# Second cross layer with its division in pieces, a second buffer of masked queries and keys in pieces; the recurrent stage shared by three engines

**Profiler page.** How to read it: one execution, slowest core, us unless ns; L and a number is a source line. 1 busy time by engine, 2 the same in 40 slices (tenths; PEclk the granted TensorE clock), 3 DMA queues, 4 the chain that set the end, 5 groups by cost and what they waited for, 6 DMA issues and landing times. The chain is left out here.

```text
span 1665.3 us, 25832 instructions
## 1 busy us (share of the span) xinstructions
PE 1492.9 (90%) x9887; PEld 1108.7 (67%) x9887; DVE 1042.8 (63%) x1604; ACT 738.7 (44%) x986; POOL 508.7 (31%) x640
## 2 busy tenths in 40 slices
PE   7979999999999979799998879998998999983498
PEld 5768787877877658699996645555664554441397
DVE  5865657666663457566666987777767775037631
ACT  4535555554444335434441115555554556841120
POOL 1003534353557630000003005444444445820000
PEclk9989999999999989699998989999999999986699
DMA  4432433333333100132232222111212200000272
GB/s 166 153 107 81 128 121 121 111 117 96 96 112 86 32 28 1 51 102 92 85 101 76 84 93 77 54 50 52 76 53 76 74 29 1 2 26 0 101 229 86
DMA packets 68767, 134.25 MB, mean 81 GB/s; under 512 B 8962, under 2 KB 39220, under 8 KB 68660
## 3 DMA queue, kind: packets, MB, share of 16 engines
q1 hardware_dynamic: 68468, 132.74, 24.4%
q10 hardware_dynamic: 192, 0.05, 0.0%
HBM read 98.64 MB, written 17.30 MB: 70 GB/s over the span
## 5 line engine op out<-in xcount | busy, mean ns | idle before, releaser
L887 ACT ACTIVATE P<-score 128x1024 f32<-128x1024 f32 x256 | 255.2, 1023 | 171.2 <-PE score L1359 171.2
L667 POOL CAST st<-ef 32x512 fp32r<-32x512 f32 x384 | 234.0, 609 | 315.2 <-PE score L1359 270.6
L2023 DVE TENSOR_REDUCE mx<-bank 128x1 f32<-128x512 f32 x384 | 247.3, 686 | 102.4 <-PE bank L1374 100.9
L1359 PE MATMUL score<-qs,st 97*128 97x512 f32 x512 | 174.2, 430 | 5.1 <-DMA qs<-shift 3.9
L1896 DVE TENSOR_REDUCE mx<-bank 128x1 f32<-128x512 f32 x192 | 123.6, 685 | 74.8 <-PE bank L1174 66.0
L626 POOL TENSOR_TENSOR sum<-sum,P 128x512 f32<-128x512 f32 x82 | 108.4, 1322 | 184.3 <-ACT P L801 184.3
L801 ACT ACTIVATE P<-score 128x1024 f32<-128x1024 f32 x128 | 129.4, 1024 | 69.2 <-PE score L1160 66.9
L1374 PE MATMUL bank<-ef,qm 128*128 128x512 f32 x384 | 142.1, 431 | 19.0 <-DVE mx L2023 14.2
L1124 PE MATMUL bank<-w_split,c_hi 128*128 128x256 f32 x768 | 147.3, 292 | 0.6 <-ACT v L897 0.6
L1390 PE MATMUL bank<-P,v 128*17 128x256 f32 x2048 | 137.0, 388 | 0.0
L1359 PEld LDWEIGHTS score<-qs,st 97*128 97x128 f32 x512 | 84.7, 191 | 74.5 <-ACT P L887 33.2
(11 more groups left out here) (358 smaller groups left out, 2652.2 us busy)
## 6 DMA issues: line engine op xcount, KB each, us to landing
c_hi<-split_ctx SPq DMA_DIRECT2D x48, 512.0 KB, 3.3
c_lo<-split_ctx SPq DMA_DIRECT2D x48, 512.0 KB, 4.8
w<-k SPq DMA_DIRECT2D x128, 128.0 KB, 3.6
arena<-in_L_ffn_W SPq DMA_DIRECT2D x16, 1024.0 KB, 5.4
c_in<-in_ctx SPq DMA_DIRECT2D x16, 512.0 KB, 3.9
split_ctx<-c_hi SPq DMA_DIRECT2D x16, 512.0 KB, 3.6
split_ctx<-c_lo SPq DMA_DIRECT2D x16, 512.0 KB, 4.8
w1raw<-in_L_ffn_w SPq DMA_DIRECT2D x8, 1024.0 KB, 4.9
```

The costliest lines, as they stand in the source:

```text
L667: pool.tensor_copy(st1[32 * block:32 * block + 32, k, :], ef1[rows, g % ERING, part, :].bitcast(F32)).then_inc(a[f"st{k}"], 16)
L887: act.activation(P1[:, index % PRING, :], score[n % 2][:], ACT.Exp).then_inc(a["p"], 1)
L1359: last = mm(score[n % 2][:, 512 * j:512 * j + 512], st1[0:97, pair, 128 * k:128 * k + 128], qs1[0:97, u % 2, 2 * pair:2 * pair + 2, :], st ...
L2023: v.tensor_reduce(mx1[:, u % 2, i, n:n + 1], bank_of(a, g + 1, f"m{n}")[:], AX.X, ALU.max).then_inc(a["red"], 1)
```

**Timings so far.**

| what | us |
| --- | --- |
| median of 3 runs (lowest, highest) | 1664.59 (1664.46, 1668.33) |
| the profiled execution: its own time / its span | 1667.36 / 1665.3 |
| PE / DVE / ACT / POOL busy over the span | 1492.9 / 1042.8 / 738.7 / 508.7 |
| PE busy in 1180 to 1220, in 1260 to 1300 (40 us each) | 40.00, 32.62 |
| PE's granted clock in the same two stretches | 1.00, 0.96 |
| PE busy in 1140 to 1180; its granted clock | 35.66; 0.91 |
| POOL busy in 1060 to 1100 | 18.89 |
| 1005 to 1465: PE's maxima products wait for the VectorE reductions, in all (longest) | 14.2 (5.0), in 26 waits |
| 1005 to 1465: the reciprocals of `finish`, 128x512, x3 | 10.0 |

**Reference program.**

```python
def _L1_xattn_ref(query, key, value, ...):          # query [2,256,256], key = value = ctx_1024 [2,4096,256]
    Q, K, V = proj(query, wq, bq), proj(key, wk, bk), proj(value, wv, bv)   # 16 heads of 16
    energy = einsum('bhqd,bhkd->bhqk', Q, K) / sqrt(16)
    attn = softmax(energy, axis=-1)
    out = einsum('bhqk,bhkd->bhqd', attn, V)
    return out.transpose(0, 2, 1, 3).reshape(B, S, 256) @ wo.T + bo

def _L1_attn_ref(x, w, u, mix_k, mix_v, mix_r, Wk, Wv, Wr, Wo):
    x_prev = pad(x, ((0, 0), (1, 0), (0, 0)))[:, :-1]
    xk, xv, xr = (x_prev + mix * (x - x_prev) for mix in (mix_k, mix_v, mix_r))
    k, v, sr = xk @ Wk.T, xv @ Wv.T, sigmoid(xr @ Wr.T)
    # scan over t, carry (p, q, o) = (0, 0, -1e30), w_exp = -exp(w)
        no = maximum(o, u + k_t);  A = exp(o - no);  Bc = exp(u + k_t - no)
        out = (A * p + Bc * v_t) / (A * q + Bc)
        no2 = maximum(w_exp + o, k_t);  A2 = exp(w_exp + o - no2);  B2 = exp(k_t - no2)
        p, q, o = A2 * p + B2 * v_t, A2 * q + B2, no2
    return (sr * outs) @ Wo.T

x = x + _L1_xattn_ref(layernorm(x), ctx_1024, ctx_1024, ...)
x = x + _L1_attn_ref(layernorm(x), ...)
```

**Modification.** In the second cross layer the masked queries get a second buffer, in columns of the split weights that this layer doesn't use, and from unit 1 on GpSimd makes them, up to two units ahead. The division of a unit is spread over the next chunks' steps of the next unit: eight reciprocals of 64 columns, one between two reductions, then the products and the bias, one at a time. The last division in the stepped loop stays whole. The six products of each key projection are dealt to slots of a step (two behind the second score, four behind the fourth, or two and two and one place later), also in the first step of every second unit; mixtures move by up to one place. The recurrent block's weights are loaded, turned and copied in the last steps of the cross layer. Its mixing is `x * mix + (1 - mix) * x_prev`, the second term on ScalarE; keys and values are copied out by ScalarE; two differences and one product go to GpSimd; all is done for each half of the channels, and the last division for each half and batch. ScalarE ends four of the stages with a one-element square root.

```diff
+        qm1b = at("qm1b", 34816, [HPU1, 512], F32R)
+        def masked_queries1(u):
+            return qm1[:] if u % 2 == 0 else qm1b[:, :, 256:512]
+        def slots_of(t):
+            if t >= CHUNKS or t % (2 * NCH) == NCH:
+                return [()] * 8, (4, 6), 3
+            if t // NCH % 2 == 0:
+                return [(), (0, 1), (), (2, 3, 4, 5), (), (), (), ()], (4, 6), 3
+            return [(), (0, 1), (), (2, 3), (4, 5), (), (), ()], (5, 7), 4
 # GpSimd, cross1
+                def high_queries(u):
+                    b, half = unit_of(u)
+                    pool.wait_ge(set1["q"], 2 * b + half + 1)
+                    if u >= 2:
+                        pool.wait_ge(a["ms"], a.n("ms", 16 * NCH * (u - 1)))
+                        pool.wait_ge(a["ql"], a.n("ql", 8 * (u - 1)))
+                    for h in range(HPU1):
+                        pool.tensor_scalar(masked_queries1(u)[:, h, :], qT1[:, half, S * b:S * b + S], mask_16th[:, h:h + 1], None, ALU.mult).then_inc(a["qh"], 1)
                 queries(0)
+                high_queries(1)
                 for g in range(CHUNKS):
                     if g % NCH == 2 and g // NCH + 1 < UNITS:
                         queries(g // NCH + 1)
+                    if g % NCH == 4 and g // NCH + 2 < UNITS:
+                        high_queries(g // NCH + 2)
 # VectorE, cross1
+                def finish_part(u, part, h):
+                    if part == 1:
+                        last = v.reciprocal(den[:, 64 * h:64 * h + 64], den[:, 64 * h:64 * h + 64])
+                    if part == 2 and h % 4 == 1:
+                        v.tensor_tensor(out, out, den1[:, n, :], ALU.mult).then_inc(dve_chain, 1)
+                    if part == 3 and h % 4 == 1:
+                        last = v.tensor_scalar(oT1[:, k, S * b:S * b + S], oT1[:, k, S * b:S * b + S], bias[:, 4 + k:5 + k], None, ALU.add)
...
+                        if g > NCH and t < CHUNKS:
+                            finish_part(g // NCH - 1, g % NCH, h)
-                    if g > 0 and g % NCH == 0:
+                    if g > 0 and g % NCH == 0 and t > CHUNKS:
                         finish(g // NCH - 1)
-                    if i == 0 and 0 < t < CHUNKS:
-                        high_queries(u)
 # TensorE, cross1
-                        if i and t < CHUNKS:
-                            if n in (2, 3):
-                                keys(t, (n - 2,))
-                            if n in (5, 7) and u % 2 == 0:
+                        if t < CHUNKS:
+                            keys(t, slots_of(t)[0][n])
+                            if i and n in (5, 7) and u % 2 == 0:
                                 values(t, n // 2 - 2)
+                    if CHUNKS + 2 < t < CHUNKS + 7:
+                        n = t - CHUNKS - 3
...
+                                last = nc.tensor.transpose(bank[0][:, 256 * f + 128 * o:256 * f + 128 * o + 128], rw_nat[:, n, o, 128 * f:128 * f + 128], ident[:])
 # GpSimd, recurrent block
+                for m in range(2):
+                    pool.wait_ge(rw["s"], 3 * m + 3)
+                    pool.tensor_tensor(rw_A[:, m], rw_o[:, m, :, 0:S], rw_no[:, m], ALU.subtract).then_inc(rw["pa"], 1)
+                    pool.tensor_tensor(rw_Bc[:, m], rw_uk[:, m], rw_no[:, m], ALU.subtract).then_inc(rw["pa"], 1)
+                    pool.wait_ge(rw["ex"], 2 * m + 2)
+                    pool.wait_ge(rw["kv"], 5 + m)
+                    pool.tensor_tensor(rw_no[:, m], rw_Bc[:, m], rw_v[:, m], ALU.mult).then_inc(rw["pa"], 1)
 # ScalarE, recurrent block
+                for n in range(3):
+                    for f in range(2):
+                        act.activation(rw_y[:, n, f, :, 1:S], xt[:, f, :, 0:S - 1], ACT.Copy, scale=rw_rest[:, n, f:f + 1]).then_inc(rw["y"], 1)
+                for m in range(2):
+                    act.wait_ge(rw["pj"], m + 1)
+                    act.activation(rw_k[:, m]..., score[0][:, 512 * m:512 * m + 512], ACT.Copy).then_inc(rw["kv"], 1)
+                    act.activation(rw_uk[:, m]..., score[0][:, 512 * m:512 * m + 512], ACT.Identity, bias=rw_vec[:, 1, m:m + 1]).then_inc(rw["kv"], 1)
+                for m in range(2):
+                    act.wait_ge(rw["pj"], m + 3)
+                    act.activation(rw_v[:, m]..., score[1][:, 512 * m:512 * m + 512], ACT.Copy).then_inc(rw["kv"], 1)
+                for m in range(2):
+                    act.wait_ge(rw["s"], 3 * m + 4)
+                    act.activation(rw_A2[:, m], rw_A2[:, m], ACT.Exp)
+                    act.activation(rw_B2[:, m], rw_B2[:, m], ACT.Exp).then_inc(rw["ex"], 1)
+                    act.wait_ge(rw["pa"], 3 * m + 2)
+                    act.activation(rw_A[:, m], rw_A[:, m], ACT.Exp)
+                    act.activation(rw_Bc[:, m], rw_Bc[:, m], ACT.Exp).then_inc(rw["ex"], 1)
 # VectorE, recurrent block: mixing, then running_maxima(m) for both halves, states(m) for both halves, then
+                for b in range(B):
+                    for m in range(2):
+                        link(v.reciprocal(rw_den[:, m, b], rw_den[:, m, b]))
+                        link(v.tensor_tensor(rw_num[:, m, b], rw_num[:, m, b], rw_den[:, m, b], ALU.mult))
+                        dve.wait_ge(rw["kv"], 7 + m)
+                        v.tensor_tensor(rw_out[:, m, b], rw_num[:, m, b], rw_sr[:, m, b], ALU.mult).then_inc(rw["o"], 1)
 # ScalarE, ends of stages 1, 2, 4 and 5
+            act.activation(bias[0:1, 15:16], ones[0:1, 0:1], ACT.Sqrt)
             stage_end(act, 1)
```

More of the change, by code:

```diff
@@ L365, in hidden_bank @@
             return score[m // 2 % 2][:, 512 * (m % 2):512 * (m % 2) + 512]
[L367 to L377, removed]
+        rw = {k: sem("rw_" + k) for k in "w tr trc y mx pj kv s pa ex o out res".split()}
+        rw_vec = at("rw_vec", 51200, [5, 2])
+        rw_wexp = at("rw_wexp", 51216, [2])
+        rw_rest = at("rw_rest", 51224, [3, 2])
+        rw_nat = at("rw_nat", 40960, [4, 2, D])
+        rw_W = at("rw_W", 23168, [4, 2, D])
+        rw_y, rw_x = (at(f"rw_{k}", 3072 * n, [3, 2, B, S]) for n, k in enumerate("yx"))
+        rw_k, rw_v, rw_uk, rw_sr, rw_no, rw_A, rw_A2, rw_B2, rw_num, rw_den, rw_out = (
+            at(f"rw_{k}", 6144 + 1024 * n, [2, B, S]) for n, k in enumerate("k v uk sr no A A2 B2 num den out".split()))
+        rw_o, rw_p, rw_q = (at(f"rw_{k}", 17408 + 1032 * n, [2, B, S + 1]) for n, k in enumerate("o p q".split()))
+        rw_Bc = rw_uk
         SL = 2 * TOK
@@ L471, in weights1 @@
             def weights1():
+                for n, w in enumerate(("w", "u", "mix_k", "mix_v", "mix_r")):
+                    for f in range(2):
+                        sp.dma_start(rw_vec[:, n, f:f + 1], ins[f"L1_attn_{w}"][128 * f:128 * f + 128].rearrange("(p a) -> p a", a=1)).then_inc(rw["w"], 16)
                 for n, w in enumerate(("wq", "wk", "wv")):
@@ L493, in cross1 @@
                     load_split1(g)
+                    if g == LAG:
+                        sp.wait_ge(set1["wop"], 2)
+                        for n, w in enumerate(("Wk", "Wv", "Wr", "Wo")):
+                            sp.dma_start(rw_nat[:, n], ins[f"L1_attn_{w}"].rearrange("(o p) n -> p o n", p=128)).then_inc(rw["w"], 16)
             def attention_weights():
@@ L1043, in rwkv @@
-                act.activation(rw_A2[:], rw_A2[:], ACT.Exp)
-                act.activation(rw_B2[:], rw_B2[:], ACT.Exp).then_inc(rw["a2"], 1)
+                act.wait_ge(LN[4]["xT"], LN[4].n("xT", 2))
+                act.wait_ge(rw["mx"], 1)
+                act.wait_ge(rw["s"], 1)
+                xt = xnT.rearrange("p f (b t) -> p f b t", b=B)
+                for n in range(3):
+                    for f in range(2):
+                        act.activation(rw_y[:, n, f, :, 1:S], xt[:, f, :, 0:S - 1], ACT.Copy, scale=rw_rest[:, n, f:f + 1]).then_inc(rw["y"], 1)
@@ L1393, in mixture, with keys @@
                         last.then_inc(a["av"], 1)
-                def keys(g, parts=range(2)):
+                def keys(g, products=range(6)):
                     half, (hi, lo) = unit_of(g // NCH)[1], c1[g % 2]
                     cols = slice(128 * half, 128 * half + 128)
-                    for f in parts:
-                        if f == 0:
+                    for k in products:
+                        f, (w, c) = k // 3, ((wk_hi, hi), (wk_hi, lo), (wk_lo, hi))[k % 3]
+                        if k == 0:
                             pe.wait_ge(a[f"cr{g % 2}"], a.n(f"cr{g % 2}", 32 * (g // 2) + 32))
                             place_free(a, g, "k0")
-                        for w, c in ((wk_hi, hi), (wk_hi, lo), (wk_lo, hi)):
-                            last = mm(bank_of(a, g, "k0")[:], w[:, f, cols], c[:, f, :], start=(f == 0 and w is wk_hi and c is hi), stop=(f == 1 and w is wk_lo))
-                        if f == 1:
+                        last = mm(bank_of(a, g, "k0")[:], w[:, f, cols], c[:, f, :], start=(k == 0), stop=(k == 5))
+                        if k == 5:
                             last.then_inc(a["kp"], 1)
```

(83 more changed lines are left out.)

124 lines of the change are left out of this document (56 added, 68 removed).

**Estimate beforehand.** TensorE was taken to bound the second cross layer, one chain over all engines the recurrent block. Terms: 10 + 4 + 2 + 21 + 5 - 3 = 39 us, of which 35 taken: 1630 us, range 1619 to 1645.

**Effect.** The edit saved 2.4% of the run time.

The changed kernel takes 1628.64 us (median of 4 runs, 1623.32 to 1631.38) against 1665.11 us for the kernel before on the same chip: a ratio of 0.9756, 95% interval 0.973 to 0.9783, or 36.5 us less.

What follows compares the result with a forecast made beforehand.

Steps and rivals of the forecast that it cites:

- The divisions: Second cross layer: division in pieces of 64 columns fits between reductions; 10 us back, perhaps 4 us of lower clock.
- The dealt key products and small waits: Second cross layer: dealing out the key products and removing smaller waits may give 2 us.
- The masked queries: Second cross layer: masking moves off VectorE, where it already hid, so it gives little.
- The recurrent block: One chain over all engines, nothing overlapping; with the changes the block ends some 21 us earlier.
- The weights' turning off the chain: Recurrent block: turning of weights leaves the chain, from 1494.2 to the mixing at 1498.8, some 4.5 us.
- the earlier, halved projections: Recurrent block: mixing starts TensorE earlier, keys come by halves; VectorE's wait shrinks from 7.36 to about 3 us.
- The first output product: Recurrent block: its start was to move from 1549.7 to about 1527 us.
- copies and differences leave VectorE (about 6 us): Recurrent block: VectorE is rid of copies and differences, about 6 us.
- the overlap of the last division with the output product: Recurrent block: half of the last division's 6.54 us and the products behind it overlap the output product.
- The tail of the cross layer: Second cross layer's end: weights' turning and copies, about 4 us, load it while TensorE is busy; 3 us back.
- The table loads: Four layer norms: preloaded square root removes four table loads of 1.28 us from their chains; 5 us.
- The rival: GpSimd's masking products over 1.3 us each delay key copies, 30 us and more; recurrent half gain; about 1671 us; slower 0.03.

**Why the prediction came out right in total, and which steps did not.**

The main cause of the measured 36.5 us (40.7 between the profiled executions) is idle time taken off two chains: 21.5 us in the second cross layer, where TensorE and its weight loads no longer wait so long for VectorE between maxima, and 15.7 us in the recurrent block, where work moved ahead of the block and halves overlap. Within the cross layer the largest single part is the division in pieces: with it alone whole again, the two steps that hold it grew by 13.6 us together and TensorE's waits of 4.3 and 5.1 us came back.

- **The divisions (forecast 10 us and 4 us of lower clock): right.** The two steps shrank by 6.66 and 6.80 us, 13.5 together. Of this, 4.34 and 5.05 us were the waits. Before the change the granted clock fell to 0.5 (1.2 GHz) during the first wait, for 6.8 us, and at the end of the second, for 3.4 us; afterwards it stayed at 1.00 through both. TensorE worked 5.2 and 3.1 us of these at 0.5, which by an estimate from these rows costs half of 8.3, about 4.1 us: the rest of the 13.5. With the division alone whole again the clock fell there again, for 3.4 and 6.8 us.
- **The dealt key products and small waits (forecast 2 us): mis-sized by a factor of four.** The eleven plain steps, those without a division and without value projections beside them, shrank by 8.2 us. With the key products put back in two halves and the mixtures at their old places the plain steps returned to 15.5 to 16.0 and 15.05 us, and the layer took 11.0 us more. Beside the two long waits the list of TensorE's waits for reductions holds only 4.8 us, in 24 short ones, and the forecast took 2 us. But that list is of the products alone. The weight loads of the same products idled 73.0 us ahead of them between 1005 and 1465 us, 51.4 us of it until a reduction ended, and most of that overlaps other products. In the eleven plain steps this idle time was 36.1 us before, 27.0 us after, and 35.7 us with the products back in their old places: it moves with the 8.2 us, while the short waits of the list went only from 4.8 to 1.4 us, and to 5.1 us with the old places.
- **The masked queries (forecast to give little): nothing that the runs can tell.** With one buffer, masked by VectorE again, the layer took 584.7 us; in the four kernels that keep GpSimd's masking and the rest of the layer it took 581.1 to 584.7 us.
- **The recurrent block (forecast 21 us beside the table load): the step that failed most.** It gave 15.7 us with the table load of 1.3 us, so 14.4. The weights' turning off the chain and the earlier, halved projections gave what was said and more (13.8 us ahead of the first scan, the load and VectorE's two copies included; VectorE's wait for the projections went from 7.36 to 3.35 us, with 3 forecast), and the wait of 3.96 us for the exponentials is gone. The first output product, forecast some 22.7 us earlier, came 19.0 us earlier from the block's start, the load included. What failed is the part of "copies and differences leave VectorE (about 6 us)" that GpSimd took over: while GpSimd runs one of its operations, VectorE's own stretch by 6.1 us in all (1.75, 2.33, 1.83, 1.58, 2.33 and 2.22 us for 0.68, 1.27, 0.74, 0.68, 1.27 and 1.27). So the stretch from the first scan to the last division's reciprocal shrank only from 25.7 to 24.2 us. With these six operations back on VectorE it took 21.7 us, and the block 51.35 us, 2.3 less than 53.65. What also failed is the overlap of the last division with the output product: from its reciprocal to the end of the block it took 15.0 us in one go and 13.5 to 15.2 us in pieces, so the pieces gave nothing that can be told from the spread. The residual additions stand behind the last reciprocal on VectorE, and the third and fourth output product wait for them (2.09 us).
- **The tail of the cross layer (forecast 3 us back): 1.6 us.** Four steps of the tail went from 8.82 to 9.23 us each. TensorE's weight loads for the scores idled 11.3 us in these steps before, in part until ScalarE's exponentials ended, and 9.4 us after, so part of the turning went into idle time.
- **The table loads (forecast 5 us): right for the waits, 4.95 us,** as the run without the early square roots showed. How much of it reaches the end is not shown.
- **The rival (GpSimd's masking over 1.3 us each, holding up the keys): didn't happen.** The products took 0.91 us each (7.27 us for eight), and the steps beside them kept their 14.81 and 16.67 us.

That the total of 35 us met 36.5 us is in part luck: the 6 us too few for the key products and the 7 us too many for the recurrent block nearly cancel.

The stretching follows the other engine's end closely. The two engines take turns: GpSimd's six operations ended at 1480.52, 1482.19, 1485.26, 1486.75, 1488.43 and 1491.26 us, and the six stretched ones of VectorE, each begun before that, at 1481.07, 1482.74, 1485.80, 1487.30, 1488.98 and 1491.81, always 0.54 or 0.55 us behind. GpSimd's in turn ended 0.95 to 1.21 us behind the end of the VectorE operation that was running when they began. Each looks like work begun when the other engine let go.

The Trainium skill (SBUF — State Buffer, section "Who interferes with whom") says that VectorE and GpSimd share one pair of ports, held as an exclusive lock for a whole instruction. By its section "SBUF: two separate sides", an operation of VectorE with two SBUF inputs contends for it with a GpSimd operation that reads SBUF. The trace agrees: the stretched operations have two SBUF inputs each, and the times above are those of waiting, not of sharing.

**What to carry to other kernels.**

When TensorE and VectorE pace each other through a few banks, put no long VectorE operation between two reductions, and spread TensorE's independent products over the step; here each was worth 8 to 14 us, and the second is under-read in a list of the products' waits: read the idle time ahead of their weight loads too. Work with two tensor inputs moved from VectorE to GpSimd on a chain where VectorE stays busy can cost more than it saves: look for VectorE rows that suddenly take twice their time. Before cutting a last operation in pieces, look whether what consumes the pieces is queued behind the remaining ones on the same engine; here it was, and the pieces gave nothing that could be told.

**What the hardware showed that I had not expected.**

- VectorE's 128x512 difference of two SBUF tensors took 0.68 us alone and 1.75 us beside a GpSimd operation with two inputs, a scan pair 1.27 and 2.33 us.
- The four normalising operations of the local attention's layer norm took 1.38 us before and 1.89 us after, where they start 1.2 us earlier. The first of them took 0.91 us instead of 0.41; it began while GpSimd was filling tiles with constants. In the kernel without the early square roots the four begin behind these fills and take 1.38 us again. So 0.5 us of the 1.28 us that the earlier table load gives there are lost; that the fills are the cause is argued from the times alone.
- Blocks with the same code differed by up to 4 us between executions (local attention, 99.2 to 103.5 us), more than some effects looked for here; the same plain step of the cross layer repeated within 0.04 us from kernel to kernel.
